# A recurrent layer with experts and an MLP: where the MLP's inner blocks are computed and down-projected

## The diff under test

Twenty MLP blocks instead of 10 are down-projected in stage 1, in four groups of five. The running sum stays in SBUF as bf16 (`ya[t]`, one tile per token tile): groups 2 to 4 first add the old sum by a matmul with the identity. Nothing of `ya` goes to DRAM. The other 12 blocks are not computed in stage 1 at all: each stage-2 tile transposes its normalized tokens, computes gate and up in three segments of four blocks, transposes the hidden values and down-projects them. Their gate and up weights (24 blocks) are loaded at the end of the table transfers. Weight buffers in stage 1 go from 8 to 6, PSUM accumulators of stage 2 from 3 to 2.

```diff
 order = []
-    for i in range(4 * NPAIR):
-        order += [("mlp", i, 0), ("mlp", i, 1)]
...
+    for grp in range(NGRP):
+        order += [("mlp", GP * grp + c, b) for c in range(GP) for b in range(NB)]
+        order += [("down", grp, t) for t in range(NT)]
...
+        e.wait_ge(pe_u, at["mlp", NICA - 1, NB - 1] + 1)
...
+        for i in range(NGUX):
+            load_gul(i)
         for s in range(NTAB):
             e.wait_ge(st_tab[s], 16 * ((NCH - s + NTAB - 1) // NTAB))
...
+                if NSLOT <= n < NSLOT + 10:
+                    for c in range(2 * (n - NSLOT), 2 * (n - NSLOT) + 2):
+                        if c < NICB:
+                            e.dma_start(out=wd_ic[c], in_=d_wd[NICA + c]).then_inc(ld_wd, 16)
+                        else:
+                            e.dma_start(out=wo_c[c - NICB], in_=d_wo[c - NICB]).then_inc(ld_wo, 16)
...
+                if i:
+                    e.matmul(ps[n % 2], c_identb[:], ya[j][:, ts(s, 512)], start=True, stop=False)
+                for c in range(GP):
...
+                    mm = e.matmul(ps[n % 2], h_a[j // 4][:, j % 4, c, :], wda[c][:, ts(s, 512)],
+                                  start=(i == 0 and c == 0), stop=(c == GP - 1))
...
+        def x_transposes(w):
...
+            for c in range(KC):
+                mm = e.transpose(ps_xf[:, ts(c)], xnl[:, ts(c)], c_identb[:])
...
+        def late_gate(w, seg):
...
+            for kc in range(KC):
+                mm = e.matmul(ps_mg.rearrange("p (j n) -> p j n", j=4), xf[:, ts(kc)],
+                              gu_late[2 * seg][:, :, kc, :], start=(kc == 0), stop=(kc == KC - 1))
...
+        def h_transposes(w, seg):
...
+            for c in range(4):
+                mm = e.transpose(ps_ht[seg % 2][:, ts(c)], hm[seg][:, ts(c)], c_identb[:])
...
+                if g == 0:
+                    x_transposes(w)
+                for seg in range(NSEG):
+                    if g == 3 + 4 * seg:
+                        late_gate(w, seg)
+                    if g == 4 + 4 * seg:
+                        late_up(w, seg)
+                    if g == 9 + 4 * seg:
+                        h_transposes(w, seg)
+                if 18 <= g < 18 + 2 * NSEG:
+                    late_down(w, g - 18)
+                if g >= 23 and g < 23 + KC:
+                    wo_chunk(w, g - 23)
...
-        def load_ya(t):
-            e.wait_ge(pe_ya, t)
-            e.dma_start(out=yat, in_=d_ya[t]).then_inc(ld_ya, 16)
...
+                if g == 3:
+                    evict_x(w)
+                for seg in range(NSEG):
+                    if g == 6 + 4 * seg:
+                        late_silu(w, seg)
+                    if g == 12 + 4 * seg:
+                        evict_h(w, seg)
```

More of the change, by code:

```diff
@@ L31 @@
 NG = 32
-ND = 8
-NPA = 5
-NICA = 2 * NPA
+GP = 5
+NGRP = 4
+NICA = GP * NGRP
 NICB = NIC - NICA
-A_HA = 0
-A_WDA = A_HA + NB * 4 * NICA * 256
-A_WK = A_WDA + NICA * 2048
+NSEG = NICB // 4
+NGU = 6
+A_YA = 0
+A_HA = A_YA + NT * 2048
+A_WDA = A_HA + NB * 4 * GP * 256
+A_WK = A_WDA + GP * 2048
 A_WV = A_WK + 16384
@@ L46 @@
 A_GU = A_XN + KC * XS * 2
-A_ZB = A_GU + 16384
+A_ZB = A_GU + NGU * 2048
 A_Z2 = A_ZB + 2 * 2 * 516 * 4
@@ L52 @@
 A_KEYS = A_TK + 4096
[L55 to L58, removed]
-B_XT = A_WQ
[L60 to L67, removed]
+A_END = A_KEYS + 2048
+B_WD = A_HA
+B_SLOT = [A_WK + i * 4096 for i in range(NSLOT)]
+B_PD = A_WK + NSLOT * 4096
+B_XT2 = B_PD + 2 * 2048
+B_OT = A_MIX
+B_XNL = B_OT + 4096
+B_RWT = B_XNL + 2048
+B_XF = B_RWT + 2 * 2048
+B_HM = B_XF + 2048
+B_HT = B_HM + NSEG * 1024
+B_DG = B_HT + NSEG * 1024
+B_XT = A_WQ
+B_GU = A_XN
+NGUX = 5
+B_WO = A_ZB
+B_GUL = B_WO + KC * 2048
+assert B_WD + NICB * 2048 <= A_WK and B_XT2 + 8192 <= A_MIX and B_DG + 1024 <= A_WQ
+assert B_GU + NGUX * 8192 <= A_ZB and B_GUL + 8192 <= A_END
 def ts(i, n=128):
@@ L137, in u32 @@
         return ar_u[:, off // 4:off // 4 + n]
-    xin = [f32(A_WDA + i * 4096, 1024) for i in range(4)] + [f32(A_MIX + 8192 + i * 4096, 1024) for i in range(4)]
+    xin = [f32(A_YA + i * 4096, 1024) for i in range(4)] + [f32(A_MIX + 8192 + i * 4096, 1024) for i in range(4)]
     x_at = (0, 1, 2, 3, 4, 5, 6, 7, 0, 1, 2, 3, 6, 7, 0, 1)
@@ L150, in build @@
     sr = [b16(A_SR + i * 2048, 1024).rearrange("p (t a n) -> p t a n", t=4, a=2) for i in range(2)]
-    gu_w = [b16(A_GU + i * 2048, 1024) for i in range(8)]
-    h_a = [b16(A_HA + b * NICA * 1024, 4 * NICA * 128).rearrange("p (t c n) -> p t c n", t=4, c=NICA)
+    gu_w = [b16(A_GU + i * 2048, 1024) for i in range(NGU)]
+    h_a = [b16(A_HA + b * GP * 1024, 4 * GP * 128).rearrange("p (t c n) -> p t c n", t=4, c=GP)
            for b in range(NB)]
[L154 to L170, removed]
+    wda = [b16(A_WDA + i * 2048, 1024) for i in range(GP)]
+    ya = [b16(A_YA + t * 2048, 1024) for t in range(NT)]
+    xnt = [b16(A_YA + 16384 + i * 2048, 1024) for i in range(2)]
     q_b = [b16(A_Q + j * 1024, 512) for j in range(4)]
@@ L187, in build @@
     wo_c = [b16(B_WO + i * 2048, 1024) for i in range(KC)]
-    yat = b16(B_YT, 1024)
     xnl = b16(B_XNL, 1024)
-    rwt = b16(B_RWT, 1024)
+    rwt = [b16(B_RWT + i * 2048, 1024) for i in range(2)]
+    xf = b16(B_XF, 1024)
+    hm = [b16(B_HM + i * 1024, 512) for i in range(NSEG)]
+    ht = [b16(B_HT + i * 1024, 512) for i in range(NSEG)]
     xt = [f32(B_XT + i * 4096, 1024) for i in range(2)] + [f32(B_XT2 + i * 4096, 1024) for i in range(2)]
@@ L194, in build @@
     diag = [b16(B_DG + i * 256, 128) for i in range(4)]
+    gu_late = [b16(B_GU + i * 8192 if i < NGUX else B_GUL, 4096).rearrange("p (j k n) -> p j k n", j=4, k=KC)
+               for i in range(2 * NSEG)]
     pg = []
@@ L209, in build @@
     ps_t = [ps_d.ap().bitcast(BF16)[:, ts(i, 1024)] for i in range(2)]
-    ps_e = [ps_a, ps_d, ps_b]
+    ps_e = [ps_a, ps_d]
     ps_o = ps_c
+    ps_xf = ps_b.ap().bitcast(BF16)[:, 0:1024]
+    ps_mg, ps_mu = ps_b[:, 0:512], ps_b[:, 512:1024]
+    ps_ht = [ps_c.ap().bitcast(BF16)[:, i * 1024:i * 1024 + 512] for i in range(2)]
     ld_vec, ld_keys = sem("ld_vec"), sem("ld_keys")
@@ L220, in build @@
     ld_wq = [sem("ld_wq%d" % i) for i in range(4)]
-    ld_gu = [sem("ld_gu%d" % i) for i in range(8)]
-    st_ya = [sem("st_ya%d" % i) for i in range(NB)]
-    ld_wda = [sem("ld_wda%d" % i) for i in range(NICA)]
+    ld_gu = [sem("ld_gu%d" % i) for i in range(NGU)]
+    ld_wda = [sem("ld_wda%d" % i) for i in range(GP)]
     st_rw = [sem("st_rw%d" % i) for i in range(2)]
     gath = [sem("gath%d" % i) for i in range(NSLOT)]
-    ld_d = [sem("ld_d%d" % i) for i in range(ND)]
-    ld_ya = sem("ld_ya")
-    ld_rw = sem("ld_rw")
+    ld_gul = [sem("ld_gul%d" % i) for i in range(2 * NSEG)]
+    ld_wd = sem("ld_wd")
+    ld_wo = sem("ld_wo")
+    ld_rw = [sem("ld_rw%d" % i) for i in range(2)]
     ld_xt = [sem("ld_xt%d" % i) for i in range(4)]
@@ L265, in build, with h1_part @@
     at = {x: n for n, x in enumerate(order)}
     NUN = len(order)
[L268 to L280, removed]
+    def h1_part(ic, b):
+        return h_a[b][:, :, ic % GP, :]
@@ L282, in units @@
     def units(u):
         return range(9 * u // 2, 9 * (u + 1) // 2)
[L286 to L309, removed]
@@ L312, in build @@
[L312 to L330, removed]
@@ L348, in sync_prog @@
         load_xt(1)
-        e.wait_ge(dv_prob, NB)
-        e.wait_ge(pe_sim, NT)
+        for i in range(2):
+            e.wait_ge(st_rw[i], 16 * 8)
         e.wait_ge(pe_k, NU)
@@ L354, in sync_prog @@
         e.wait_ge(pe_r, NU)
[L355 to L363, removed]
         def load_rw(t):
-            e.dma_start(out=rwt, in_=d_rw[t]).then_inc(ld_rw, 16)
+            e.dma_start(out=rwt[t % 2], in_=d_rw[t]).then_inc(ld_rw[t % 2], 16)
         def store_out(t):
@@ L379, in sync_prog @@
         load_xt(3)
-        e.dma_start(out=yat, in_=d_ya[0]).then_inc(ld_ya, 16)
         load_rw(0)
+        load_rw(1)
         for t in range(NT):
-            if t + 1 < NT:
+            if t + 2 < NT:
                 e.wait_ge(pe_wo, t + 1)
-                load_rw(t + 1)
+                load_rw(t + 2)
             if t == NT - 1:
@@ L416, in load_gu, with load_wda @@
         def load_gu(c):
-            e.dma_start(out=gu_w[c % 8], in_=gu_src(c)).then_inc(ld_gu[c % 8], 16)
+            e.dma_start(out=gu_w[c % NGU], in_=gu_src(c)).then_inc(ld_gu[c % NGU], 16)
+        def load_wda(grp):
+            for c in range(GP):
+                e.dma_start(out=wda[c], in_=d_wd[GP * grp + c]).then_inc(ld_wda[c], 16)
         for m in range(KC):
@@ L425, in gpsimd_prog @@
             e.dma_start(out=wq_m[m], in_=d_wq[m]).then_inc(ld_wq[m], 16)
-        for c in range(8):
+        for c in range(NGU):
             load_gu(c)
         n = 0
-        for pair in range(2, NPAIR):
-            end = at["mlp", 4 * (pair - 2) + 3, 1] + 1
+        for ic in range(NGU // 2, NICA):
+            grp = ic // GP
+            if ic % GP == NGU // 2:
+                if grp:
```

(230 more changed lines are left out.)

40 lines of the change are left out of this document (8 added, 32 removed).

## What the kernel has to compute

```python
xn = layernorm(x)
s = (sigmoid(mix_r(xn) @ Wr.T) * wkv(mix_k(xn) @ Wk.T, mix_v(xn) @ Wv.T)) @ Wo.T   # a scan over tokens
scores, indices = top8_of_key_pairs(xn @ Wq.T, keys)          # 32 experts per token
w = silu((xn * down_embed[indices]).sum(-1)) * softmax(scores)
experts = (w[..., None] * up_embed[indices]).sum(experts)
mlp = (silu(xn @ Wg.T) * (xn @ Wu.T)) @ Wd.T
out = x + s * silu(mlp + experts)
```

## Baseline

| what | value |
|---|---|
| time, median of 3 runs (lowest to highest) | 1854.16 us (1847.69 to 1963.89) |
| span of the profiled execution, slowest core (it has no other time of its own) | 1832.3 us |
| spans of the eight cores | 1813.2 to 1832.3 us |
| TensorE busy | 1341.1 us, 73% |
| VectorE busy | 1232.8 us, 67% |
| ScalarE busy | 810.2 us, 44% |
| GpSimd busy | 791.1 us, 43% |
| DMA share of the chain that ended last | 70% |

### Profiler output for the unedited kernel

The page is one execution under the profiler, slowest core; times in us unless marked ns, Lnnn a source line. Parts: engine busy times, 40 slices in busy tenths (PEclk is TensorE's granted clock), DMA queues, the critical chain, the costliest instruction groups (busy, mean ns, idle before and its releaser), DMA issues.

```text
span 1832.3 us, 23410 instructions; the slowest of 8 cores (1813.2 to 1832.3 us)
## 1 busy us (share of the span) xinstructions
PE 1341.1 (73%) x5536; PEld 517.4 (28%) x5536; DVE 1232.8 (67%) x2843; ACT 810.2 (44%) x1618; POOL 791.1 (43%) x908
## 2 busy tenths in 40 slices
PE   1699979998899889997333566676665776666666
PEld 1344434443344334443000121222121221122221
DVE  6666776666766775665544677677676776777777
ACT  3644454445544553443322444444444444444444
POOL 3222122211222221222554676666666565666664
PEclk9999989999999999998555787988888988888888
DMA  9999999999999999998999999999999999999998
GB/s 231 174 111 118 139 119 127 136 131 137 106 116 122 118 119 133 118 121 120 281 264 265 307 321 321 326 323 315 308 326 322 320 310 320 317 330 328 321 326 288
DMA packets 152453, 413.93 MB, mean 226 GB/s; under 512 B 16384, under 2 KB 24576, under 8 KB 152320
## 3 DMA queue, kind: packets, MB, share of 16 engines
q0 software_dynamic: 129760, 370.47, 92.0%
q1 hardware_dynamic: 9504, 29.63, 4.7%
q10 hardware_dynamic: 13056, 12.34, 2.5%
HBM read 497.57 MB, written 83.89 MB: 317 GB/s over the span
## 4 chain that ended last, share of the span: by engine, by line
DMA 70%; issue 12%; PE 7%; POOL 5%; DVE 4%; ACT 1%; DVEq 0%; POOLq 0%; ACTq 0%; another core or an unknown queue 0%
DMA arena<-tabb,expi 31%; DMA tabb<-upE 23%; DMA tabb<-downE 14%; POOL arena L474 3%; DVE arena L963 2%; PE ps_a L649 1%; PE ps_d L649 1%; PE ps_b L649 1%; DMA arena<-wgS 1%; DVE arena L924 1%; PE ps_b L494 1%; PE ps_c L494 1%; PE ps_c L642 1%; POOL arena L417 1%; PE ps_a L627 1%
## 5 line engine op out<-in xcount | busy, mean ns | idle before, releaser
L474 POOL DMA_INDIRECT arena<-tabb,expi x512 | 583.2, 1139 | 364.1 <-issue 106.2
L963 DVE SCALAR_TENSOR_TENSOR arena<-arena 128x1024 bf16<-128x1024 bf16 x256 | 313.9, 1226 | 165.9 <-DMA arena<-tabb,expi 153.5
L1151 ACT ACTIVATE arena<-arena 128x1024 bf16<-128x1024 bf16 x256 | 270.5, 1056 | 314.3 <-DVE arena L970 267.6
L494 PE MATMUL ps_b<-arena 128*128 128x512 bf16 x1024 | 255.9, 394 | 45.7 <-DVE arena L867 30.9
L649 PE MATMUL ps_a<-arena 128*128 128x512 bf16 x384 | 140.6, 457 | 151.8 <-DVE arena L924 135.9
L494 PE MATMUL ps_c<-arena 128*128 128x512 bf16 x1024 | 246.5, 383 | 0.0
L970 DVE TENSOR_TENSOR arena<-arena 128x1024 bf16<-128x1024 bf16 x256 | 176.6, 690 | 101.7 <-DMA arena<-tabb,expi 91.0
L867 DVE TENSOR_TENSOR arena<-arena,ps_c 128x512 bf16<-128x512 bf16 x128 | 86.0, 684 | 195.1 <-PE ps_c L494 165.3
L649 PE MATMUL ps_d<-arena 128*128 128x512 bf16 x320 | 119.4, 466 | 128.0 <-DVE arena L924 109.9
L413 POOL DMA_DIRECT2D tabb<-upE x128 | 66.2, 517 | 317.8 <-DMA tabb<-upE 307.8
L1156 ACT ACTIVATE wfin<-dots 128x1 f32<-128x1 f32 x512 | 101.5, 203 | 224.4 <-DVE arena L963 173.2
(11 more groups left out here) (120 smaller groups left out, 1677.2 us busy)
## 6 DMA issues: line engine op xcount, KB each, us to landing
tabb<-downE POOLq DMA_DIRECT2D x128, 256.0 KB, 15.8
tabb<-upE POOLq DMA_DIRECT2D x128, 256.0 KB, 16.5
arena<-x_nat SPq DMA_DIRECT2D x32, 512.0 KB, 13.0
arena<-wgS POOLq DMA_DIRECT2D x32, 256.0 KB, 18.7
arena<-wuS POOLq DMA_DIRECT2D x32, 256.0 KB, 19.9
arena<-wdT POOLq DMA_DIRECT2D x32, 256.0 KB, 19.0
arena<-tabb,expi POOLq DMA_INDIRECT x512
out_nat<-arena SPq DMA_DIRECT2D x15, 512.0 KB
```

The costliest lines, as they stand in the source:

```text
L474: e.indirect_dma_start(out=gslot[n % NSLOT], out_offset=None, in_=d_tabb, in_offset=IndirectOffsetOnAxis(ap=expi[:, n:n + 1], axis=0)).the ...
L494: mm = e.matmul(out, w[:, ts(kc)], rhs(kc), start=(kc == 0), stop=(kc == KC - 1))
L963: e.scalar_tensor_tensor(out=gslot[slot][:, 0:1024], in0=gslot[slot][:, 0:1024], scalar=1.0, in1=xnl, op0=ALU.mult, op1=ALU.mult, accum_ou ...
L1151: e.activation(out=pdot[q % 2], in_=pdot[q % 2], func=AF.Copy, accum_out=dots[:, g:g + 1]).then_inc(ac_dots, 1)
```

## Expected

The prediction took the DMA engines to bound both stages. From 1854 us it took 22 off for the `ya` round trip and added 5 for later gathers: about 1837 us, range 1802 to 1880.

## Timing with the edit

The edit cost 6.0% of the run time.

The change made the kernel slower by 6%: 1.0597 of the time before, 95% interval 1.0501 to 1.0694. The median of all five runs is 1999.54 us, but runs in which the cores of one die were slow as a group are left out of all comparisons, which leaves 1974.16 and 1945.74 us here against 1846.59 to 1854.16 us before. The profiled run took 1974.16 us and its slowest core has a span of 1972.6 us; the other cores' spans go down to 1891.8 us.

What follows compares the result with a forecast made beforehand.

Steps and rivals of the forecast that it cites:

- The DMA engines bound both stages.: Both stages: DMA engines limit the time, busy share 1.03 at 123 GB/s in stage 1, 0.98 at 316 GB/s in stage 2.
- The table transfers hide this: Stage 1, TensorE: 352 fewer wide matmuls net, about 77 us, bring no gain because the table transfers cover them.
- The round trip of `ya`: DMA: 32 transfers of 256 KB disappear; their queue took 46 us, 30 us by bytes; 15 to 30 us taken off.
- Stage 2, from the first gather on, takes the extra matmuls: Stage 2: added TensorE and ScalarE work per tile fits under the gathers; 5 us added for gathers that start later.
- the prediction's 28: Stage 2, TensorE: about 28 more wide matmuls per tile, 7.5 us at 0.267 us each.
- The strongest way to the other side: Stage 2: bursts of eight matmuls, 205 us in all, delay accumulator slots; a third drains the DMA queue, giving about 1905 us.

## Afterwards

### Why the prediction was wrong

The prediction said about 1% faster (1837 us, 1802 to 1880), with 0.17 for slower by over 2%. The kernel became 6% slower. The main cause is one wait on GpSimd, the engine that issues the transfers converting the expert tables; it made stage 1, everything up to the first gather, 101 us longer. The changed kernel loads the down weights of each group of blocks into the buffers of the group before, and so GpSimd waits, three times, until TensorE has finished that group's down-projection: 156.0 us in all. The transfers that convert the expert tables stand behind this wait in the same queue. With the wait and the five loads that need it moved behind the turn's transfers, and nothing else touched, the kernel took 0.9873 of the time before (0.9839 to 0.9908) where the change as it was made took 1.0597 (1.0501 to 1.0694).

The lines that did it are not among those of the diff shown ahead. They put the wait in front of the loop that issues the transfers:

```diff
+            if ic % GP == NGU // 2:
+                if grp:
+                    e.wait_ge(pe_u, at["down", grp - 1, NT - 1] + 1)
+                load_wda(grp)
...
             while n < NTAB + 2 + 83 * end // 45:
                 cast_tab(n)
```

Point by point:

- *"The DMA engines bound both stages."* Right for the kernel before, and it is why the wait is so dear. No gather starts before the last table transfer has landed, so the time in which the DMA engines run dry is added to stage 1. The share from 200 to 800 us fell from 1.02 to about 0.81 (0.79 to 0.83 over the cores), 0.21 x 600 = 126 us of DMA time; moving the wait brought the first gather forward by 128 us. The stage became only 101 us longer, which fits: with the wait moved the first gather came 26 us earlier than before the change.
- *"The table transfers hide this", said of TensorE's work in stage 1.* This is the step that failed: the change to stage 1's order was put at nothing. It took for granted that the transfers go on back to back whatever TensorE does. They are issued by an engine that also waits for TensorE, in program order, and at most six are in flight. With the wait out of the way, GpSimd issued 254 transfers from 200 to 800 us, 2.36 us each, so six cover 14 us of a wait of 52 us. Three times 52 less 14 is 114 us, an estimate close to the 126 us of lost share. A full DMA share in the profile of before says that the engines were fed then; it does not say that the changed program still feeds them.
- *It could be read off the full diff*, by the lines above. That the wait is tens of us long was within reach too: 16 down-projection units of 10 to 12 matmuls and some 3.5 steps of the recurrent part of about 28, at the 0.218 us each of before, make 56 to 63 us as an estimate. Measured: 52 us in the mean, but that it comes so close is luck. Part of the units were done when GpSimd came to the wait: in the three waits of the profiled core the trace has 168, 156 and 158 matmuls of TensorE, not 258 to 290, and over 156.0 us these 482 took 0.32 us each, since TensorE waited in between.
- *The round trip of `ya`* (the sum of the first blocks, which went through DRAM before), *15 to 30 us off.* Right in size as DMA time: the queue that carried it took 46 us before and 20 us after. With the wait moved the kernel was 1.3% faster, where the prediction's sum was 0.9%. How much of this is the round trip, and how much the weight loads that no longer stand ahead of the table's end, was not measured apart.
- *Stage 2, from the first gather on, takes the extra matmuls, 5 us added.* That they fit under the gathers is borne out; the 5 us did not show. From first to last gather the changed kernel took 945 us and the kernel before 952 us, on the median core of each. Leaving all the late MLP work out, with the wait moved, gave 0.9802 in place of 0.9873, 13 us; but that is 72 wide matmuls (512 columns) per tile, where the prediction's 28 were net of the 44 that stage 2 of the kernel before did.
- *The strongest way to the other side* was named wrongly: bursts of matmuls that delay the gathers. With all of that work left out and the early wait kept, the kernel was still 1.0498 of the time before (1.0457 to 1.0539).
- *The weight ring of six in place of eight* was a suspect after the result, since TensorE waited 99.8 us for gate weights. Those waits are a consequence: the weight loads stand behind the same wait on GpSimd, and with it moved TensorE no longer waited for gate or up weights, still with six buffers.

Putting three early waits of this kind into the kernel before, without the rest of the change, lowered the DMA share from 1.02 to about 0.96 and cost about 40 us (1862.36 and 1869.19 us against 1823.97 to 1830.18 us). That is less than in the changed kernel, where the waits came to 156.0 us: on the profiled core these were 15.4, 52.0 and 20.4 us long, and less 14 us each they make 46 us.

What stays open: in the profiled run of the change, two of the eight cores also had a lower DMA share in stage 2 (0.90 and 0.93) at a lower granted clock (0.85). No run here shows whether one brought the other; the cores of the kernel with the wait moved showed neither (0.97 to 0.98 at 0.88 to 0.91).

### What to carry to other kernels

An engine that issues the transfers which bound a stage must not wait, ahead of them, for anything that they do not need: put the work of the binding queue first in each turn and the wait last, or keep enough transfers in flight to cover the wait (six of 2.36 us covered 14 us of 52; more were not tried). When a diff adds a wait to such an engine, price it as the wait's length less the time in flight, once for each time it stands there: by estimate 114 us here, where 126 us of DMA time were lost. The Trainium skill ("DMA: Bandwidth & Descriptors", section "SWDGE vs HWDGE vs iDMA") says that transfers that convert the type can only be issued from GpSimd; no run here tries another engine.

### What the runs showed of the hardware

With the late MLP work left out of stage 2 TensorE had about 720 matmuls in place of 1550 from 1200 to 1700 us and its granted clock, a mean between the two levels of 1.2 and 2.4 GHz, fell to between 0.60 and 0.64; the gathers went on at 317 to 328 GB/s and a DMA share of 0.98 to 0.99. So a granted clock as low as 0.60 did not slow the gathers when TensorE had that little work. On two cores of the changed kernel, with all the work and a clock of 0.85, they moved 296 and 306 GB/s; whether the clock had a part in that is not shown.
